# Windowed attention and a top-2 expert layer: transposes of the attention products moved from TensorE to VectorE, normalisation to ScalarE, the order of one block changed

### What does this kernel compute?

```python
def attn(x):                            # 16 heads of 16, window of 64 keys, causal
    q, k, v = x @ Wq.T, x @ Wk.T, x @ Wv.T
    scores = q @ k.T / 4 + bias         # bias: 0 where i - 64 < j <= i, else -inf
    return (softmax(scores) @ v) @ Wo.T
def ffn(x):                             # 8 experts with 128 hidden, top 2; shared with 256 hidden
    scores = sigmoid(x @ gate_w.T + lb_bias)
    topw, topi = top_k(scores, 2)
    topw = topw / (topw.sum(-1) + 1e-8)
    for e in range(8):                  # wmean: mean weight of the tokens of expert e
        out += where(token chose e, mlp_e(x) * wmean_e, 0)
    return out + mlp_shared(x)          # mlp: (silu(x @ gate.T) * (x @ up.T)) @ down.T
x = x + attn(layernorm(x))
x = x + ffn(layernorm(x))
```

### What was edited?

`pv_copy`, `pvT_of` and `oT_of` go: VectorE transposes the products in 32x32 blocks from PSUM into `pvs`, divides, and transposes the result in 32x32 blocks into `oT`; the heads are assigned to the blocks so that this gives queries by rows. `oT` is no longer split, and the output projection is a plain fp32 product with unsplit weights (`wo`, with a load of their own). Both normalisations go from VectorE to ScalarE, as scale and bias, for which GpSimd makes minus mean times rstd. The split of the expert weights, two of the comparisons and most of the placing of tokens go from VectorE to GpSimd. The low part of the maxima is sent by ScalarE's DMA queue. TensorE runs `shift_of(b)` right behind `scores_of(b + 1)`, ahead of `pv_of(b - 1)`; the projections are cut in halves around `maxima_T`. Second transposes, logits and places come one to four blocks later, and the epilogue is adapted. The prefetch buffers of the shared expert go from five to four.

```diff
         PV, RT, BANK_A, BANK_B = 4, 5, 6, 7
         pv = ps[:, PV, 0:2 * KT * WIN].rearrange("p (r q) -> p r q", r=2 * KT)
-        pvT = ps[:, PV, 2 * KT * WIN:2 * KT * WIN + KT * P].rearrange("p (h d) -> p h d", h=HPT)
-        o_T = ps[:, PV, 0:P]
+        by_query = pvs[:, :].rearrange("p (s x d) -> p s x d", s=2, d=2 * HD)
...
     def load_mrow(b, pb):
-        for part, ready in enumerate((s_nh, s_nl)):
-            eng.wait_ge(ready, b + 1)
-            eng.dma_start(shift[32 * part:P:64, pb, :].rearrange("m (a c) -> m a c", c=32),
-                          negs[32 * part:32 * part + 32, pb, :]).then_inc(s_mr[pb], 16)
+        eng.wait_ge(s_nh, b + 1)
+        eng.dma_start(shift[0:P:64, pb, :].rearrange("m (a c) -> m a c", c=32),
+                      negs[0:32, pb, :]).then_inc(s_mr[pb], 16)
...
-            if n == 3 and 3 <= g <= NW:
-                load_weights(g - 1)
+            if n == 1 and 4 <= g < NW + 2:
+                load_weights(g - 2)
...
     def rstd_of(which, value):
         eng.wait_ge(s_st[which], TPG * value)
+        after(eng, s_yz[which], TPG * (value - 1))
         eng.tensor_tensor(rstd[:, which, :], mv[:, which, :, 1], epsb[:, :], ALU.add).then_inc(s_ve[which], 1)
-        eng.wait_ge(s_ve[which], value)
-        eng.tensor_tensor(rstd[:, which, :], rstd[:, which, :], mhalf[:, :], ALU.pow).then_inc(s_rs[which], 1)
+        eng.tensor_tensor(minus_mean[:, which, :], mv[:, which, :, 0], minus1[:, :], ALU.mult).then_inc(s_ve[which], 1)
+        eng.wait_ge(s_ve[which], 3 * value - 1)
+        eng.tensor_tensor(rstd[:, which, :], rstd[:, which, :], mhalf[:, :], ALU.pow).then_inc(s_ve[which], 1)
+        eng.wait_ge(s_ve[which], 3 * value)
+        eng.tensor_tensor(minus_mean[:, which, :], minus_mean[:, which, :], rstd[:, which, :],
+                          ALU.mult).then_inc(s_rs[which], 1)
...
+    def places(G, c):
+
+        eng.wait_ge(s_rk, 8 * (G + 1))
+        eng.tensor_tensor(picked[:, K, :, :], chosen[:, G % 2, 0, :, :],
+                          const("expert").unsqueeze(1).to_broadcast([P, TPG, E]), ALU.mult).then_inc(s_pl, 1)
+        eng.wait_ge(s_sl, G + 1)
+        eng.tensor_tensor(picked[:, 0:K, :, :], slots[:, :, :].unsqueeze(1).to_broadcast([P, K, TPG, E]),
+                          chosen[:, G % 2, :, :, :], ALU.mult).then_inc(s_pl, 1)
+        eng.tensor_tensor(seen[:, :], seen[:, :], sel[:, TPG * G, :], ALU.add).then_inc(s_pl, 1)
+        eng.wait_ge(s_pl, 9 * G + 3)
+        eng.tensor_tensor(seen[:, :], seen[:, :], sel[:, TPG * G + 1, :], ALU.add).then_inc(s_pl, 1)
+        for n, w in ((5, 4), (6, 2), (7, 1)):
+            eng.tensor_tensor(picked[:, :, :, 0:w], picked[:, :, :, 0:w], picked[:, :, :, w:2 * w],
+                              ALU.add).then_inc(s_pl, 1)
+            eng.wait_ge(s_pl, 9 * G + n)
+        eng.tensor_copy(slot[:, c, :, :], picked[:, 0:K, :, 0]).then_inc(s_ix, 1)
+        eng.tensor_copy(z[:, c, :, D + 1], picked[:, K, :, 0]).then_inc(s_pl, 1)
+        eng.tensor_copy(z[:, c, :, D], cst[:, TPG * G:TPG * (G + 1)]).then_inc(s_pl, 1)
+
+    def above(G):
+
+        lower = const("lower").rearrange("p (e f) -> p e f", e=E).unsqueeze(1).to_broadcast([P, TPG, E, E])
+        eng.wait_ge(s_rk, 8 * G + 3)
+        eng.tensor_tensor(cmp_eq[:, :, :, :], cmp_eq[:, :, :, :], lower, ALU.mult).then_inc(s_rk, 1)
+        eng.wait_ge(s_rk, 8 * G + 4)
+        eng.tensor_tensor(cmp_gt[:, :, :, :], cmp_gt[:, :, :, :], cmp_eq[:, :, :, :], ALU.add).then_inc(s_rk, 1)
+
+    def split_weights(w):
+
+        eng.wait_ge(s_wFh, w + 1)
+        eng.tensor_tensor(wF[1][:, weights_at(w), :], wraw_of[:, w % 2, :], f(wF[0][:, weights_at(w), :]),
+                          ALU.subtract).then_inc(s_wFl, 1)
+
     def scatter(G, c):
+        places(G, c)
+        eng.wait_ge(s_pl, 9 * (G + 1))
...
-        if not isinstance(g, int) or g + 3 < NG:
-            rstd_of(0, g + 4)
+        if g and g + 2 < NG:
+            rstd_of(0, g + 3)
         if old == 3:
-            if turn:
-                eng.wait_ge(s_sc[place], 64 * turn)
-            scatter(g - 3, (place + 1) % GPB)
+            above(g - 3)
+        if g >= GPB:
+            scatter(g - GPB, place)
+        if not ahead:
+            above(g - 2)
         if old:
+            if g > GPB:
+                eng.wait_ge(s_sc[(g - 1) % GPB], 64 * ((g - 1) // GPB))
             rstd_of(1, g)
+        if 3 <= g < NW + 3:
+            split_weights(g - 3)
...
         eng.wait_ge(s_P, b + 1)
         if wait:
-            eng.wait_ge(s_oTl, b)
+            eng.wait_ge(s_pvq, b)
         v = (vm, vt)[n % 2]
         for r in range(2 * KT):
             for i in range(4):
-                h = HPT * (r % 2) + 4 * (r // 2) + i
+                h = HPT * (r % KT) + 2 * i + r // KT
                 mm = eng.matmul(pv[32 * i:32 * i + 32, r, :], v[:, par, n // 2, h, :],
                                 probs[:, n % 2, h * WIN:(h + 1) * WIN], start=True, stop=True)
         mm.then_inc(s_pv, 1)
-    def pvT_of(b):
-
-        eng.wait_ge(s_pvc, b + 1)
-        for c in range(KT):
-            mm = eng.transpose(ps[:, PV, (KT + c) * P:(KT + c + 1) * P], pvs[:, c * P:(c + 1) * P],
-                               identf[:, :])
-        mm.then_inc(s_pvT, 1)
-
-    def oT_of(b):
-        eng.wait_ge(s_o, b + 1)
-        eng.transpose(o_T, o[:, :], identf[:, :]).then_inc(s_oTp, 1)
-
     def wo_of(G, tiles=range(TPG)):
         if 0 in tiles:
-            eng.wait_ge(s_oTl, BPG * (G + 1))
-            after(eng, s_lg, G)
+            after(eng, s_zTl, G)
         for t in tiles:
+            eng.wait_ge(s_oT, BPG * G + 2 * (t + 1))
             for c in range(2):
-                mm = product(bank(BANK_B)[:, t, :], lambda a: oT[:, a, c, 2 * t:2 * t + 2, :].rearrange("p b q -> p (b q)"),
-                             lambda b: wA[:, b, 3, c, :], c == 0, c == 1)
+                mm = eng.matmul(bank(BANK_B)[:, t, :], oT[:, G % 2, c, 2 * t:2 * t + 2, :].rearrange("p b q -> p (b q)"),
+                                wo[:, c, :], start=c == 0, stop=c == 1)
             mm.then_inc(s_wo, 1)
     def zT_of(G, c):
         eng.wait_ge(s_x2, TPG * (G + 1))
         eng.wait_ge(s_yz[1], TPG * (G + 1))
+        after(eng, s_lg, G)
         transposes(z[:, c], BANK_B, s_zTp)
...
                 scores_of(b + 1, par2, n2, mask_first if first else window_mask)
+            shift_of(b, g, n)
             if n == 1:
                 eng.wait_ge(s_v, g + 1)
             if old or n:
                 pv_of(b - 1, 1 - par if n == 0 else par, (n - 1) % BPG, old or n > 1)
-            if ahead and n < 3:
-                (q_of, k_of, v_of)[n](g + 1, (0,))
+            project = (q_of, k_of, v_of)[n] if ahead and n < BPG - 1 else None
+            if project:
+                project(g + 1, (0,), (0,))
+            if n == 1 and not ahead:
+                logits_of(g - 2)
+            if old == 3 and n == (3 if ahead else 2):
+                places_of(g - 3)
+            if ahead or n < BPG - 1:
+                if n == 0 and old == 3:
+                    eng.wait_ge(s_sl, g - 3)
+                maxima_T(b + 1, n2)
+            if project:
+                project(g + 1, (0,), (1,))
+            if n == 3 and ahead and old >= 2:
+                eng.wait_ge(s_x2, TPG * g)
+                logits_of(g - 2, (0,))
+            if n == 3 and ahead and old >= 2:
+                logits_of(g - 2, (1,))
             if n == 3 and ahead == 2:
                 eng.wait_ge(s_v, g + 2)
                 yT_of(g + 2)
-            if old or n:
-                pvT_of(b - 1)
-            if n == 1 and old == 3:
-                eng.wait_ge(s_sl, 5 * (g - 3) + 1)
-            if ahead or n < BPG - 1:
-                maxima_T(b + 1, n2)
-            shift_of(b, g, n)
+            if project:
+                project(g + 1, (1,))
+            if n == 1 and not ahead:
+                eng.wait_ge(s_lg, g - 1)
             if n in (1, 2) and old:
                 wo_of(g - 1, (n - 1,))
-            if ahead and n < 3:
-                (q_of, k_of, v_of)[n](g + 1, (1,))
-            if old or n:
-                oT_of(b - 1)
             if n == 0 and old >= 2:
-                logits_of(g - 2)
-            if n == 0 and old == 3:
-                eng.wait_ge(s_nm, b + 2)
-                places_of(g - 3)
-            if n == 3 and old:
+                zT_of(g - 2, (place - 2) % GPB)
+            if n == 3 and not ahead:
                 zT_of(g - 1, (place - 1) % GPB)
...
-    def pv_copy(b):
-
-        eng.wait_ge(s_pv, b + 1)
-        eng.copy(pvs[:, :], pv.rearrange("p r q -> p (r q)")).then_inc(s_pvc, 1)
-
-    def oT_hi(b, n):
-
-        eng.wait_ge(s_oTp, b + 1)
-        eng.copy(oT[:, 0, :, n, :], o_T.rearrange("p (c q) -> p c q", c=2)).then_inc(s_oTh, 1)
+    def normalise(which, G, c=0):
+
+        eng.wait_ge(s_rs[which], G + 1)
+        for t in range(TPG):
```

(190 more changed lines are left out.)

86 lines of the change are left out of this document (27 added, 59 removed).

### What does the profiler show before the change?

How to read it: one execution, slowest core, us unless ns; L and a number is a source line. 1 busy time by engine, 2 the same in 40 slices (tenths; PEclk the granted TensorE clock), 3 DMA queues, 4 the chain that set the end, 5 groups by cost and what they waited for, 6 DMA issues and landing times.

```text
span 578.5 us, 16631 instructions
## 1 busy us (share of the span) xinstructions
PE 520.4 (90%) x5631; PEld 426.4 (74%) x5631; DVE 459.3 (79%) x1590; ACT 331.9 (57%) x768; POOL 190.6 (33%) x241
## 2 busy tenths in 40 slices
PE   6799999999999999999999986877899999999795
PEld 5467776767776776776777655777799899898685
DVE  6657888889889899899888874877777777675897
ACT  3467666666576576666666633232477777774232
POOL 5101003213313313312312320530166665664671
PEclk9799999999999999999999997999899999999998
DMA  7500002212212312212201213465665555553994
GB/s 259 180 2 4 37 5 76 81 52 76 93 39 76 102 31 82 95 31 75 75 17 63 75 66 119 127 184 175 219 168 154 162 153 161 163 152 124 389 399 140
DMA packets 42481, 67.71 MB, mean 117 GB/s; under 512 B 9756, under 2 KB 28575, under 8 KB 42400
## 3 DMA queue, kind: packets, MB, share of 16 engines
q1 hardware_dynamic: 33856, 42.46, 23.8%
q0 software_dynamic: 6528, 16.86, 8.0%
q10 hardware_dynamic: 2016, 7.34, 4.0%
HBM read 35.75 MB, written 31.66 MB: 117 GB/s over the span
## 4 chain that ended last, share of the span: by engine, by line
PE 50%; DVE 29%; DMA 7%; ACT 6%; issue 6%; POOL 2%; DVEq 0%; POOLq 0%; SPq 0%; ACTq 0%
PE ps L487 28%; DVE rmax L1068 8%; PE ps L546 5%; DMA y_rows<-vm,dest 5%; PE ps L561 3%; PE ps L574 2%; PE ps L556 2%; PE ps L610 2%; PE ps L541 2%; DVE xs L1260 2%; DVE wF L1104 1%; DVE mrow L1265 1%; DVE yT L1043 1%; PE ps L772 1%; DVE z L1058 1%
## 5 line engine op out<-in xcount | busy, mean ns | idle before, releaser
L487 PE MATMUL ps<-wF,wA 128*128 x648 | 106.4, 303 | 4.7 <-DVE wA L1385 4.3
L874 ACT ACTIVATE probs<-ps 128x1024 f32<-128x1024 f32 x64 | 65.7, 1026 | 62.2 <-PE ps L561 61.1
L443 POOL DMA_INDIRECT z_slots<-z,slot x64 | 63.4, 991 | 106.6 <-DVE slot L1165 79.5
L1068 DVE TRANSPOSE_TENSOR_REDUCE rmax<-ps 128x32 f32<-128x1024 f32 x64 | 79.8, 1247 | 20.8 <-PE ps L546 19.5
L487 PEld LDWEIGHTS ps<-wF,wA 128*128 128x128 f32 x648 | 86.3, 190 | 10.9 <-issue 9.8
L472 POOL DMA_INDIRECT y_rows<-vm,dest x72 | 70.0, 972 | 72.1 <-ACT vm L1020 48.2
L546 PE MATMUL ps<-bd,kT 64*128 64x256 f32 x512 | 66.6, 380 | 0.0
L406 POOL TENSOR_TENSOR rstd<-mv,epsb 128x2 f32<-128x2 f32 x32 | 6.5, 202 | 177.8 <-DVE mv L1053 177.7
L487 PE MATMUL ps<-yT,wA 128*128 128x256 f32 x384 | 61.3, 297 | 2.4 <-DVE yT L1043 2.4
L487 PEld LDWEIGHTS ps<-yT,wA 128*128 128x128 f32 x384 | 50.2, 192 | 9.6 <-issue 5.7
L546 PEld LDWEIGHTS ps<-bd,kT 64*128 64x128 f32 x512 | 49.9, 191 | 5.1
(11 more groups left out here) (179 smaller groups left out, 1165.5 us busy)
## 6 DMA issues: line engine op xcount, KB each, us to landing
kT<-z_slots SPq DMA_DIRECT2D x72, 129.0 KB, 2.3
zT_scratch<-zT SPq DMA_DIRECT2D x16, 512.0 KB, 2.7
bd<-y_rows SPq DMA_DIRECT2D x8, 512.0 KB, 9.6
out<-xs SPq DMA_DIRECT2D x16, 256.0 KB, 5.8
wraw_of<-wffn SPq DMA_DIRECT2D x10, 384.0 KB, 3.3
xs<-x SPq DMA_DIRECT2D x7, 512.0 KB, 6.7
wA<-zT_scratch ACTq DMA_DIRECT2D x7, 512.0 KB, 4.2
shift<-negs SPq DMA_DIRECT2D x128, 2.0 KB
```

Of the source, the lines that this page charges most:

```text
L443: eng.indirect_dma_start(z_slots, bass.IndirectOffsetOnAxis(ap=slot[:, c, j, t:t + 1], axis=0), z[:, c, t, :], None, bounds_check=E * REGI ...
L487: mm = eng.matmul(out, lhsT(a), rhs(b), start=start and n == 0, stop=stop and n == 2, skip_group_check=skip)
L874: eng.activation(probs[:, n % 2, :], S[n % 2].rearrange("p a c -> p (a c)"), ACT.Exp, scale=HD ** -0.5).then_inc(s_P, 1)
L1068: eng.tensor_reduce(rmax[:, n % 2, 0:32], S[n % 2].rearrange("p a (c q) -> p (a c) q", q=32), AX.X, ALU.max, apply_transpose=True).then_in ...
```

### How fast was the old version?

| | |
|---|---|
| median of 3 runs | 577.09 us (575.85 to 578.55) |
| the profiled execution, its own time | 580.26 us |
| its span | 578.5 us |
| granted TensorE clock, mean | 0.98 |
| busy over the span: PE, DVE, ACT, POOL | 520.4, 459.3, 331.9, 190.6 us |
| busy in 160 to 220 us: PE, DVE, ACT, POOL | 56.84, 53.37, 39.68, 15.37 us |
| busy in 380 to 520 us (expert tiles): PE, DVE, ACT, POOL | 128.64, 104.92, 90.01, 67.61 us |

### What happened to the run time?

The kernel now needs 3.6% more time.

| | before | after |
|---|---|---|
| median, 10 runs each | 578.62 us | 599.96 us |
| lowest to highest | 575.85 to 583.09 us | 597.66 to 605.03 us |
| span of the profiled execution | 578.5 us | 596.9 us |
| first to last maxima of the sweep (starts) | 327.4 us | 343.7 us |

The ratio is 1.0358 (95% interval 1.0317 to 1.0399): 3.6% slower, where 3.7% faster was forecast. Of the 18.4 us between the spans 16.3 us arise between the first and the last maxima, so the loss lies in the attention sweep.

What follows compares the result with a forecast made beforehand. TensorE was taken to bound the attention sweep, VectorE close behind. Saving 1.3 us plus 0.5 us idle, less 0.4 us, gives 1.4 us a group, 21 us over 15 groups: 577.1 to 556 us, range 543 to 571 us.

Steps and rivals of the forecast that it cites:

- GpSimd takes the rest and was idle three quarters of the time: Attention sweep: remaining moved work goes to GpSimd, mostly idle before; no time was priced for it.
- the losing case: Attention sweep: subtraction waits about 0.5 us a block, GpSimd's many small operations delay VectorE; 586 us; slower by over 0.5%: 0.09.
- The sum, 1.4 us a group and 21 us in all: Attention sweep: 1.3 us plus 0.5 us idle time, less 0.4 us; 1.4 us net over 15 groups, 21 us.
- less 0.4 us: Per group, given back where the subtraction waits earlier for its transfer, or VectorE for the hidden half of z.
- Three transposes less per block on TensorE: Per block two transposes of products (0.22 us) and one of attention output (0.11 us) go; 1.3 us a group.
- The output projection as four fp32 products: TensorE, per group: twelve passes (1.64 us) become four fp32 products, about 1.7 us; so even.
- Some of TensorE's idle time goes too: Attention sweep: of TensorE's idle 1.1 us a group, half a microsecond is saved.
- VectorE's new transposes: VectorE's 32x32 transposes of 256 and 128 columns: estimated 0.35 and 0.2 us, 2.2 us a group.
- ScalarE trades ... about even: Attention sweep: ScalarE gives up copies of the products and takes normalisations, about even.
- The way to a slower kernel that the forecast named: Subtraction right behind next scores waits 0.5 us a block, GpSimd holds up VectorE; 586 us; slower by over 0.5%: 0.09.

Runs made afterwards that it cites:

- the whole new order: Kernel before, no operation moved: subtraction early, projection products halved around the transposed maxima, negation right behind the maxima, transposition of products behind transposed maxima; 624.2 us, ratio 1.0751.
- the whole order back: Changed kernel, moved operations left in place, with the order of before on TensorE and VectorE and the old queue for the maxima transfers; 614.8 us, ratio 1.0564.
- TensorE's alone: Changed kernel with only TensorE's order of before put back, VectorE's order and the transfers as changed; 621.5 us, ratio 1.0688.

### Why was the prediction wrong?

**The main cause of the measured loss.** The change moved the split of the expert weights from VectorE to GpSimd, as an fp32 subtraction of 128x768 elements of 1.81 us. In each of ten groups it starts just ahead of VectorE's cast of the maxima, which reads and writes SBUF and then takes 1.40 to 1.50 us instead of 0.17, ending with the split (in one group at 216.34 and 216.31 us). The cast is in the chain that sets the pace: maxima, negation, cast, transfer, subtraction, exponential. With the split replaced by a memset, which reads nothing, the kernel took 580.7 us against 598.9 us with it: 18.2 us (17 by their ratios to the kernel before, as the two were timed on different chips), most of the 21.3 us between the two medians of before and after. This meeting of split and cast is called the collision below; the prolonged casts themselves are 13 us. The Trainium skill, SBUF — State Buffer, "Who interferes with whom", says that a VectorE copy or cast in a two-port mode contends with GpSimd for a shared pair of ports, that a VectorE instruction with two SBUF inputs contends with a GpSimd instruction that reads SBUF but not with one that only writes it, and that whichever is issued later is blocked until the first is done. The traces agree: the cast (1.50 us), a maximum of two SBUF operands (1.50 us) and a division of two SBUF operands (1.73 us) ended 0.03, 0.04 and 0.15 us behind the split, the reduction from PSUM kept its 0.28 us, and the maximum took 0.18 us beside the memset. That the cast ran in a two-port mode no run here shows.

**The step that failed: "GpSimd takes the rest and was idle three quarters of the time".** The forecast priced work put on GpSimd at nothing, by GpSimd's idle time. Idle it was, and after the split it waited 2.57 us for VectorE again; but what counts is what VectorE does during those 1.81 us. The forecast did name a way in which GpSimd holds up VectorE, but as many small operations and in the losing case only. It was the one large one.

**The sum, 1.4 us a group and 21 us in all, failed as well.** The forecast added 1.3 us of transposes and 0.5 us of idle time saved, less 0.4 us. With the collision gone the kernel took 580.7 us against 580.5 us for the kernel before beside it, and it had even left the split out. So nothing of the 21 us came. By terms:

- Three transposes less per block on TensorE, 1.3 us a group: they went. TensorE's recorded busy time fell from 283.5 to 262.6 us in the 300 us from 40 to 340, with the collision gone.
- The output projection as four fp32 products, forecast at 1.7 us a group and so even: two of them take 0.86 us in the chain of the changed kernel (205.45 us), 1.72 for four. This was right.
- "Some of TensorE's idle time goes too": here the saving was lost. With the collision gone TensorE waited 29.5 us ahead of the transposed maxima in that stretch, against 5.4 us before. The forecast took TensorE to be the bound throughout, since VectorE stays below it in busy time; it did (246.1 against 262.6 us), but not in each step. Over 9 us of a group (199.9 to 208.9 us, around two maxima) VectorE has one gap of 0.42 us, and in groups 4 to 12 it comes to three of the four maxima straight from other work. With the collision gone the steps between maxima take 5.29, 5.46, 4.79 and 5.36 us, against 5.29, 5.21, 5.66 and 4.91 before: what the third gained the second and fourth lost. That VectorE's queue is the cause is read from the traces; no run tested it by itself.
- VectorE's new transposes, forecast at 0.35 and 0.2 us: 0.45 and 0.31 measured, 0.84 us a group more than forecast. And the negation, now right behind the maxima, makes VectorE wait about 0.44 us in each block for TensorE's transposition (28.4 us over the 64 blocks, against 0.4 us before).
- "ScalarE trades ... about even": in busy time, yes (179.3 against 191.0 us from 40 to 340). But its queue now holds the transfer of the low part of the maxima, and ScalarE stood idle 53.8 us there, ahead of the copies behind it, until VectorE had made that part. What this costs was not tested by itself.

**The way to a slower kernel that the forecast named** was a wait of 0.5 us a block for the transferred maxima, 586 us. The wait came (22.7 us, all of it in 23 of the 64 blocks), but mostly as the collision's effect: without the split it was 4.9 us instead of 18.4 between 40 and 340 us. With the subtraction moved ahead and nothing else, the kernel before took 587.8 us, 9 us more; with the subtraction put back late, the changed kernel took 632.2 us, 32 us more. A wait in the trace told where the lateness ended, not where it began.

**The clock.** TensorE's granted clock was full from 40 to 340 us before; after, it was 0.96 on average, with seven stretches at 1.2 instead of 2.4 GHz, and 0.98 without the split. Five of the seven begin 3.9 to 4.7 us behind the end of a split, where TensorE had waited for the late transfer, and all five are absent without the split, where two others come. So part of the lower clock goes with the collision. But idle time in sum doesn't explain it: the kernel before with the whole new order was busy only 245.5 of those 300 us and kept 1.00. What lowers the clock in the rest stays open; between 0.96 and 1.00 it is worth at most 12 us.

**What stays open.** The weight split was not put back on VectorE, nor moved to a moment at which VectorE reads PSUM, so it isn't shown what the whole change without the collision gives with the split done. Why the changed kernel is worse in the old order (614.8 us with the whole order back, 621.5 us with TensorE's alone) was not isolated either: with it the exponential starts later (from 40 to 340 us ScalarE stood idle 129.2 and 120.6 us ahead of the exponentials, against 24.4 us in the changed kernel), and the normalisation, the halves of z and y and the copy of the queries stand behind it in ScalarE's queue. That these make the loss is argued from the queues. The granted clock was lower there as well, 0.91 and 0.94 against 0.96, and the split still collided, in the first of the two with the division.

### What carries over to other kernels?

Before work goes to GpSimd because it is idle, look up which VectorE instructions run beside it. Here one long GpSimd operation that reads SBUF held a cast, a maximum and a division of VectorE on SBUF until it was done, and ten such meetings with a 0.17 us instruction in the critical chain cost 18 us with all that followed from them. When one instruction's longest duration is many times its median, put the two engines' timelines side by side and compare the ends, before moving anything. And a saving on the busiest engine counts only in those steps of the loop in which that engine ends last: here one step of four got shorter.

### What was not expected of the hardware?

- A VectorE cast of 32x32 elements took 1.50 us beside GpSimd's 128x768 subtraction and 0.17 us alone; written as a maximum it took 1.50 us too, and only 0.18 us beside a 0.74 us memset of GpSimd.
- GpSimd takes 1.81 us for the subtraction that took VectorE 0.95 us; ScalarE takes 0.59 us for the normalisation of 128x256 elements that took VectorE 0.39 us.
- A 32x32-block transpose on VectorE costs 0.45 us for 256 columns out of PSUM and 0.31 us for 128 out of SBUF.
- A small DMA issued from ScalarE occupies its queue for 0.52 us (median of 64; 0.50 to 1.28).
